# Second product of an expert pair in two row groups and two banks, with some transposes of probabilities moved to a bank of the scores

## The diff under test

The output product of a pair had one 128 x 512 matrix of second weights, zero off its two blocks of 64 x 256, and wrote one bank. Now each tile of the pair has a product of its own, over 64 rows of the array, into a bank of its own; the second weights are stored 256 wide without the zero blocks, so their memset goes and the buffer moves. The second bank was where probabilities were transposed in the stage of the pairs. They now go to the score bank of their own group, except those of group 3, which go to bank S0 after the maxima of the next segment's group 0 have been taken from it; in that pair the transposes stand behind the outputs on TensorE, and their copy behind two exponentials on ScalarE.

```diff
-        w2_now = sb("w2_now", [P, NB, 2 * D])
...
+        w2_now = flat[:, at:at + NB * D].rearrange("p (s n) -> p s n", s=NB)
+        at += NB * D
...
+        def in_first(i, j):
+            return j == 3 and i + 1 < NSEG and wide(i + 1)
+
+        def turns_late(a):
+            return a >= 2 and in_first((a - 2) // 4, (a - 2) % 4)
+
         def turned(i, j):
-            return Y[:, 1, :] if 4 * i + j + 2 >= WIDE else S[j][:, :]
+            return S[0 if in_first(i, j) else j][:, :]
...
-                    sp.dma_start(w2_now[t * HID:(t + 1) * HID, s, t * D:(t + 1) * D],
+                    sp.dma_start(w2_now[t * HID:(t + 1) * HID, s, :],
...
-            step(pool.memset(w2_now[:, :, :], 0.0))
...
-                dve.scalar_tensor_tensor(yb[:, s, :, :], Y[:, 0, :].rearrange("p (t c) -> p t c", t=2), 0.0, xg[:, s, :, 0:D], ALU.max, ALU.add)\
+                dve.scalar_tensor_tensor(yb[:, s, :, :], Y[:, :, 0:D], 0.0, xg[:, s, :, 0:D], ALU.max, ALU.add)\
...
# ScalarE, loop over the pairs
                 turn_x2(n)
-                turn(a)
+                if not turns_late(a):
+                    turn(a)
                 soften(a, 0)
+                if turns_late(a):
+                    turn(a)
...
# TensorE, outputs(n)
-                    pe.matmul(Y[:, 0, t * D:(t + 1) * D], selb[:, j:j + 1].broadcast_to([3 * E, P]), b2_b[:, :],
-                              start=(t == 0), stop=False)
+                    pe.matmul(Y[:, t, 0:D], selb[:, j:j + 1].broadcast_to([3 * E, P]), b2_b[:, :],
+                              start=True, stop=False)
                 pe.wait_ge(hT_done, n + 1)
-                pe.matmul(Y[:, 0, :], hT[:, :], w2_now[:, s, :], start=False, stop=True).then_inc(y_psum, 1)
+                for t in range(2):
+                    half = slice(t * HID, (t + 1) * HID)
+                    last = pe.matmul(Y[:, t, 0:D], hT[half, :], w2_now[half, s, :], start=False, stop=True)
+                last.then_inc(y_psum, 1)
...
# TensorE, scores(i, js)
-                    pe.wait_ge(pt_done, 4 * (i - 1) + 2)
+                    pe.wait_ge(pt_done, 4 * (i - 1) + 3)
...
# TensorE, turn_probs(i, j)
-                if 4 * i + j + 2 > WIDE:
-                    pe.wait_ge(pt_done, 4 * i + j)
+                if in_first(i, j):
+                    pe.wait_ge(max_done, 4 * (i + 1) + 1)
+                if j == 0 and i and in_first(i - 1, 3):
+                    pe.wait_ge(pt_done, 4 * i)
...
# TensorE, loop over the pairs
                 turn_x2(n)
-                turn(a)
+                if not turns_late(a):
+                    turn(a)
                 if n >= 1:
                     outputs(n - 1)
+                if turns_late(a):
+                    turn(a)
```

More of the change, by code:

```diff
@@ L1173 @@
 POOL_PAD = 5
-POOL_ROUTER = 21
-POOL_ALL = 36
+POOL_ROUTER = 20
+POOL_ALL = 35
 def kernel(L0_attn_x, L0_attn_w_in, L0_attn_b_in, L0_attn_w_out, L0_attn_b_out, L0_ffn_router_w, L0_ffn_router_b,
```

## What the kernel has to compute

```python
xn = _layernorm(x)
# attention: segments of 512 rows, every 4th row, 16 heads of 16, causal
p = softmax(where(causal, q @ k.T / sqrt(dh), -1e9)); o = p @ v
attn = o @ w_out.T + b_out
# experts: top 1 of 32
logits = xn @ router_w.T + router_b
h = relu(xn @ w1 + b1); y = relu(h @ w2 + b2)   # 256 -> 64 -> 256
ffn = y_all[argmax(logits), arange(n)]
x = x + attn + ffn
```

## The kernel as it stood

| | before |
|---|---|
| median of 3 runs | 363.67 us (362.98 to 366.26) |
| profiled execution: time / span | 365.37 us / 363.5 us |
| TensorE busy, whole span | 82% |
| TensorE busy from 170 to 330 us | 19.75 to 19.87 us of every 20 us |
| VectorE / ScalarE / GpSimd busy, whole span | 66% / 66% / 52% |
| chain that ended last | TensorE 52%, VectorE 18%, ScalarE 11%, issue 11%, GpSimd 4% |

### Profiler output for the unedited kernel

The page is one execution under the profiler, slowest core; times in us unless marked ns, Lnnn a source line. Parts: engine busy times, 40 slices in busy tenths (PEclk is TensorE's granted clock), DMA queues, the critical chain, the costliest instruction groups (busy, mean ns, idle before and its releaser), DMA issues.

```text
span 363.5 us, 9574 instructions
## 1 busy us (share of the span) xinstructions
PE 298.9 (82%) x2711; PEld 217.0 (60%) x2711; DVE 238.7 (66%) x1099; ACT 241.2 (66%) x837; POOL 187.9 (52%) x254
## 2 busy tenths in 40 slices
PE   0478688877777738899999999999999999998920
PEld 0356565655565525767777776767776777775600
DVE  2583598998988693576675666756767667567410
ACT  2533688888788622687877778787768787778400
POOL 8500341767557773045445454445454766566662
PEclk9996889989999955899999999999999999999975
DMA  5999960223222224466676666556655899677320
GB/s 162 336 277 263 364 230 17 104 89 105 80 98 89 104 105 131 128 178 196 179 210 193 185 199 176 166 153 178 167 162 154 201 214 230 181 200 165 75 26 4
DMA packets 59136, 58.80 MB, mean 162 GB/s; under 512 B 9559, under 2 KB 54727, under 8 KB 59084
## 3 DMA queue, kind: packets, MB, share of 16 engines
q1 hardware_dynamic: 49260, 39.19, 39.2%
q0 software_dynamic: 9824, 19.00, 17.4%
HBM read 34.93 MB, written 27.41 MB: 172 GB/s over the span
## 4 chain that ended last, share of the span: by engine, by line
PE 52%; DVE 18%; ACT 11%; issue 11%; POOL 4%; SPq 1%; DMA 1%; DVEq 0%; POOLq 0%; ACTq 0%
PE Y L1015 7%; PE S L1060 5%; PE X L1002 5%; PE X L992 4%; PE B L1035 4%; DVE probs L667 4%; PE Y L1070 4%; PE B L1083 4%; PE B L1095 3%; PE B L1038 3%; ACT probs L828 3%; POOL out L458 3%; ACT qT L817 3%; DVE st L480 2%; ACT xn L780 2%
## 5 line engine op out<-in xcount | busy, mean ns | idle before, releaser
L458 POOL DMA_INDIRECT out<-xin,sidx x96 | 95.2, 991 | 97.6 <-DVE xin L643 64.4
L828 ACT ACTIVATE probs<-probs,nmax 128x128 f32<-128x128 f32 x256 | 99.8, 395 | 26.3 <-DVE nmax L667 26.2
L437 POOL DMA_INDIRECT rows<-xin,pos_i x64 | 62.0, 969 | 60.9 <-DVE pos_i L561 24.2
L667 DVE CUSTOM_DVE_ANT_0 probs<-S,causal 128x128 f32<-128x128 f32 x256 | 58.6, 284 | 22.8 <-PE S L1060 19.3
L803 ACT ACTIVATE xT<-X 128x512 f32<-128x512 f32 x48 | 28.7, 597 | 35.3 <-PE X L992 34.6
L828 ACT ACTIVATION_READ_ACCUMULATOR probs<-probs,nmax 128x1 f32 x256 | 49.4, 193 | 0.0
L1015 PE MATMUL Y<-w_now,hT 128*128 128x512 f32 x96 | 49.2, 593 | 0.0
L1002 PEld LDWEIGHTS X<-xT,xin 128*64 128x64 f32 x384 | 20.0, 136 | 29.4 <-ACT xT L803 22.7
L634 DVE TENSOR_SCALAR xin<-xin 128x256 f32<-128x256 f32 x96 | 36.3, 419 | 0.0
L643 DVE SCALAR_TENSOR_TENSOR xin<-Y,xin 128x512 f32<-128x512 f32 x48 | 32.8, 682 | 4.9 <-PE Y L1015 4.5
L1002 PE MATMUL X<-xT,xin 128*64 128x128 f32 x384 | 31.6, 285 | 0.0
(11 more groups left out here) (157 smaller groups left out, 576.7 us busy)
## 6 DMA issues: line engine op xcount, KB each, us to landing
xin<-rows SPq DMA_DIRECT2D x96, 129.5 KB
xin<-in_x SPq DMA_DIRECT2D x16, 512.0 KB, 9.7
xin<-in_w SPq DMA_DIRECT2D x96, 64.0 KB
w_now<-in_w SPq DMA_DIRECT2D x96, 64.0 KB
rows<-pad SPq DMA_DIRECT2D x2, 2072.0 KB, 18.9
out<-xin,sidx POOLq DMA_INDIRECT x96, 2.9
rows<-xin,pos_i POOLq DMA_INDIRECT x64, 2.6
out<-att POOLq DMA_DIRECT2D x2, 512.0 KB
```

The source lines that it names most:

```text
L437: pool.indirect_dma_start(out=rows[:, :], out_offset=bass.IndirectOffsetOnAxis(ap=pos_i[:, n:n + 1], axis=0), in_=xin[:, k, r, :], in_offs ...
L458: pool.indirect_dma_start(out=out_rows[:, :], out_offset=bass.IndirectOffsetOnAxis(ap=sidx[:, s, t:t + 1], axis=0), in_=yb[:, s, t, :], in ...
L667: last = dve.tensor_tensor_reduce(probs[:, 4 * j + m, :], S[j][:, m * P:(m + 1) * P], causal[:, :], 1.0, HIGH, ALU.add, ALU.min, nmax[:, h ...
L828: last = act.activation(probs[:, 4 * j + m, :], probs[:, 4 * j + m, :], ACT.Exp, scale=-1.0, bias=nmax[:, h:h + 1], accum_out=psum[:, i % ...
```

## On the chip

The kernel now needs 0.63% less time.

| | before | after |
|---|---|---|
| median of 20 runs | 364.88 us | 362.60 us |
| ratio to before | | 0.9937 (95% interval 0.9913 to 0.996) |
| profiled execution: time / span | 365.37 / 363.5 us | 362.12 / 360.3 us |
| TensorE busy, whole span | 82% | 81% |
| TensorE busy, 170 to 330 us, of every 20 us | 19.75 to 19.87 us | 19.11 to 19.71 us |

What follows compares the result with a forecast made beforehand. The prediction took TensorE to bound the stage of the pairs, except the quarter between keys and values and next scores. About 0.4 us for each of 11 segments is 4 us: 363.7 - 4 = 359.7 us, range 354 to 364.5 us.

Steps and rivals of the forecast that it cites:

- within 1%: Outcome class of the whole kernel's time: within 1% of the time before, chance 0.4.
- faster by over 1%: Outcome class of the whole kernel's time: more than 1% faster than before, chance 0.5.
- the pair before the scores: Pair from keys and values to next scores: chain lies outside TensorE for 3.54 us, so nothing is won.
- the pair with the projection: Pair ending with the projection: VectorE's normalised output lands just ahead of it, so about 0.1 us is won.
- only the pair with the next keys and values keeps its 0.3 to 0.4 us: Of a segment's four pairs, only the one with the next keys and values keeps 0.3 to 0.4 us.
- The price of a product over two row groups: Output product of each pair: about 0.59 us like the hidden product, or half of 0.86 us; 0.27 to 0.4 us less.
- the pair from the scores to the attention product, counted as zero: Pair after the scores: transposes wait for maxima, copy stands behind two exponentials, so the attention product starts no sooner.
- The sum took 11 segments: Stage of the pairs: about 0.4 us won in each of 11 segments, 4 us in all.
- The strongest way to a slower kernel: Copy behind the exponentials delays the attention product 0.8 us every segment: 4 to 5 us lost, some 368 us.
- The end of the kernel: After the pairs: GpSimd scatters at its own pace, released by its own offsets; no gain counted.

## Review

### Why the prediction was right in direction and wrong in size

The forecast was 359.7 us, 4 us below the 363.7 us of the kernel before; measured are 362.60 us against 364.88 us, faster by 2.3 us. The time lay in the range; the gain was a little over half of the one forecast, and 0.6% faster falls into "within 1%", which had a chance of 0.4, behind the 0.5 of "faster by over 1%". Of the 2.9 us by which the forecast missed, 1.2 us are the base, which was a median of 3 runs and is 364.88 us over 20; the other 1.7 us are the gain.

**The main cause of the outcome.** A segment of the attention takes four pairs, told apart here by the piece of attention on TensorE at their end. The narrow product is 0.23 us shorter on TensorE in every pair (0.63 us in place of 0.86 us), but only two of a segment's four pairs pass it on: 0.22 us where the next keys and values end the pair, 0.12 us where the projection ends it. The pair between the scores and the attention product gives 0.09 us back, since its transposes of probabilities had to move behind the outputs, and the pair that ends with the next scores stays at 5.58 us. That makes 0.24 us a segment, and 2.40 us over the ten segments of the stage. With the transposes back at their early place, in another free bank, and the product still narrow, that pair took 3.54 us in place of 3.86 us and the kernel 0.9856 of the time before, in place of 0.9937. With the late transposes alone and the product wide it took 3.94 us, against 3.77 us before, and the kernel 1.0041 of the time before (0.9999 to 1.0084).

**Right: TensorE's busy share is not its share of the end.** The prediction said that in the pair before the scores the chain leaves TensorE and nothing is won there, and it held to 0.01 us: 5.58 us before, after, and with the products left out altogether. TensorE was not far behind: with the products issued twice this pair took 5.99 us. The prediction also said about 0.1 us for the pair with the projection (measured 0.12 us), because VectorE's normalised output lands just ahead of it; with the products left out this pair stayed at 3.80 us.

**Wrong in size: "only the pair with the next keys and values keeps its 0.3 to 0.4 us".** This is the first step that failed. The pair kept 0.22 us. The price of a product over two row groups was read from the hidden product (0.59 us, so 0.27 us won, which is near) and from half of the wide product's 0.86 us (so 0.4 us won, columns alone); it measured 0.63 us. With the products issued twice the second set added 0.43 us, so the columns do halve and 0.20 us goes to something paid once: in the trace the weight load of the first product waits 0.21 us, released by nothing that the profile shows, 47 times in 48 pairs:

```profile
PEld Y L1027 <- issue: 9.9, 47, 0.2
```

In the kernel before the wide product's weights, behind the same biases, waited 0.6 us in all. The likely cause is that the array changes its shape; no run changed that alone, without the second bank. The Trainium skill, in "TensorEngine Tiling (Array Packing)", section "Tiling Modes", says that a change of tiling mode, unlike a change of tile, drains the engine; it gives no price. The trace is in line with it, with 0.20 us on the way in. A price of like size stood in the trace before, too: in its chain of waits the transposes of the rows take 0.59 us behind the scores, which use 32 rows of the array, and 0.44 us behind pieces that use all 128.

```profile
271.34 0.59 PE X L992 x4
...
275.42 0.44 PE X L992 x4
```

**Wrong in what holds it: the pair from the scores to the attention product, counted as zero.** This is the second step that failed. The prediction let the attention product start no sooner, held by the maxima and by the copy behind two exponentials; it started 0.09 us later. What was overlooked is that output products, transposes and copy become a row in which each waits for the one before; in the changed kernel the copy starts 0.1 us after ScalarE is free for it, and so it is the transposes that hold it. With the wide product this row alone made the pair 0.17 us longer (3.94 us); the narrow product took only 0.08 us of it back (3.86 us), since it is 0.23 us shorter but the transposes behind it took 0.60 us in place of 0.45 us. The maxima and exponentials are the floor close below: with the products left out the pair still took 3.74 us, 0.03 us less than before, so what the prediction named would by itself have come out near its zero.

**Wrong in count.** The sum took 11 segments; ten periods lie between the first scores and the last. At 0.4 us each this is 0.4 us, which the rounding of 4.4 us to 4 us had already taken off, so that this slip cost the forecast nothing.

**The strongest way to a slower kernel** (the copy holds attention up by 0.8 us a segment, 368 us) did not happen. The attention product did start later, but by 0.09 us, and with the transposes and not the exponentials as what held the copy.

**Right: the rest.** The end of the kernel, where GpSimd scatters at its own pace, took 42.68 us before and 42.77 us after. Why the outputs take two banks, which is what drove the transposes away, was not tried here. The same page of the Trainium skill, "Restrictions and Gotchas", says that different row tiles cannot access one PSUM bank at the same time, and no run of this case shows it.

### What to carry to other kernels

Cut the period of a software pipeline by the starts of its pieces and ask of each part what ends it; a saving on an engine that is 99% busy reaches the end only in the parts that this engine ends, here 0.34 us of 4 x 0.23 us, before what was given back. When a faster form needs a buffer that something else used, price what the moved work now stands behind, in order, and look for a buffer that is free at the old time: that was worth more here (0.32 us a segment) than the whole change had brought (0.24 us). And price a packed product with the pauses around it, here 0.20 us ahead of it and 0.15 us more for the transposes behind it, not by its columns alone.

### What the runs showed of the hardware that was not expected

- A product over two row groups takes 0.63 us the first time and 0.43 us the second when it follows itself: 0.20 us are paid once, most likely for the change of shape. The transposes behind it took 0.60 us against 0.45 us behind a product over the whole array.
- With the products left out the late periods were bound by the queue that issues the loads, 28% of the chain that ended last, which stood at 1% in the kernel after; one run, so that no more is made of it.
- The granted clock of TensorE stood at 0.50, the lower of its two levels (1.2 GHz), from 130 to 145 us, after a stretch in which TensorE was about half busy (2.5 of the 5 us from 125 to 130 us); from 145 to 150 us it averaged 0.71 in the profiled execution before and 0.90 in the one after, with the same work on TensorE up to there, at the same times within 0.03 us from 136.6 us on. This put 0.9 us between the two profiled spans. Whether the change has a part in it is open: in all four kernels with the narrow weights the clock came back sooner than in the two with the wide ones (the keys' product at that place took 1.27 to 1.49 us against 2.01 us), with one profile each.
